# Token 0's softmax: a shift by each quarter's own maximum, with the quarters weighed afterwards by factors read back from DRAM

## The chip, the cores and the metric

The kernel runs as one program on one core of a Trainium2 chip. The metric is the device time of that core in microseconds (us), from a run that is not profiled. The compute engines are TensorE (PE in the rows; PEld is its weight load), VectorE (DVE), ScalarE (ACT) and GpSimd (POOL). SyncE (SP) issues most of the DMA transfers. Each engine works through its own list of instructions in order and waits on semaphores for the others.

## The reference

One transformer block over x of 8 batches x 1024 tokens x 256. Layer norm with a per-batch scale and shift, then attention with 16 heads of 16, then a gated addition; a second layer norm, an FFN with binarized weights, and a second gated addition. The attention is of two kinds. Tokens 1 to 1023 attend inside windows of 64, one window in every 128. Token 0 attends to all 1024 keys of its batch:

```python
qg = q[:, :G]                       # G = 1
gw = jnp.einsum('bghd,bshd->bhgs', qg, k) * scale
gp = jax.nn.softmax(gw, axis=-1)
gctx = jnp.einsum('bhgs,bshd->bghd', gp, v).reshape(b, G, e)
...
x = x + ga * _L0_attn_ref(h, ...)
h = _layernorm(x, axis=-1) * (1 + cb) + sb
x = x + gb * _L0_ffn_ref(h, ...)
```

The change concerns `gp`: how the maximum over all keys enters the softmax of token 0.

## The kernel before

There are two phases. The first handles attention, batch by batch; the second runs the FFN over 16 units of 512 tokens. Every engine has its order written out by hand in an `iteration(b, par)` of its own, called once for batch 0, in a hardware loop for batches 1 to 4 (`batches`), then unrolled for 5 and 6; batch 7 is `last_batch`. Batches are software-pipelined: iteration b handles batch b's windows, finishes batch b-1's output and projects batch b+1. From about 300 us on the FFN runs alone.

In an iteration the window scores come in four groups m = 0..3. TensorE writes them (`scores`, L634). VectorE takes row maxima and subtracts them (`shift_scores`, L1304 and L1310). ScalarE exponentiates (`exponentials`, L1105). VectorE sums and inverts (`invert_sums`, L1319 and L1323). TensorE turns the result (`turn_probs`, L648), and ScalarE copies it (`copy_turned`, L1141). TensorE waits in `scores` for the shift of the group before, and VectorE waits in `invert_sums` for the exponential, so the engines hand over to each other four times per batch. Early in its iteration VectorE also normalises half of batch b+1's rows (`normalise`, L1355), just when GpSimd adds a bias to the window rows (`add_win_bias`, L1853), which follows GpSimd's `spread_inverse` (L1822) and `add_out` (L1862).

Token 0 rides along. Its scores of one batch lie in `g_score`, with 128 partitions = 4 quarters of the keys x 32 padded heads, and 256 keys along the row. VectorE reduces each partition's own maximum (`global_max`, L1395). The maximum of a head lies in four partitions, so it takes two hops over TensorE:

```python
nc.tensor.matmul(small[0:1, 0:P], g_max[:], ident[:], ...)      # L706: onto one row
nc.tensor.matmul(small[:, P:P + 1], g_top[:], ones[0:1, 0:1], ...)  # L711: back to the partitions
```

Between them VectorE takes the maximum over quarters (`global_top`, L1401), and behind them it scales the result to the shift (`global_shift`, L1408), the first thing in its next iteration. ScalarE then exponentiates (`global_exp`, L1100). TensorE turns, mixes and flips the result (`global_turn`, `global_mix`, `global_flip`, L718 to L736), where the flip multiplies by `stacked`, which adds up a head's four quarters. `g_sums` keeps the sums of each batch; `spread_sums` uses all eight once in batch 7.

SyncE's list per iteration: store the rest rows of b-1 (`store_rest`, L454), load half of batch b+2 (`load_x_ln`, L431), wait until these stores have landed, load the rows of b (L436, L438) and the gate (L442), load the other half of b+3, store the window rows of b-1 (`store_win`, L448). In batch 0 it also loads 3 MB of FFN weights (`load_ffn_weights`, L466), between `load_x_ln` and the first `store_rest`.

## Time and profile before

| | us |
|---|---|
| median of 3 runs | 557.1 |
| lowest and highest run | 552.07, 560.32 |
| the profiled execution, its own time | 558.3 |
| its span, first to last instruction | 556.3 |
| mean granted TensorE clock in it | 0.981 of 2.4 GHz |

A row of a timeline gives the start of a group of equal instructions, its length, the engine and line of the kernel, and in brackets how long the engine was idle before it and who released it. Rows of a window give busy times of the engines in that stretch, the granted clock (1.00 is 2.4 GHz, 0.50 is 1.2 GHz) and the busy share of the 16 DMA engines.

### The profile page before, as it was taken

To read this page: it belongs to the slowest core of one execution; us is meant where nothing else is said; L and a number is where in the kernel's file an instruction comes from. 1 tells how busy PE (TensorE), PEld (TensorE's weight loads), DVE (VectorE), ACT (ScalarE), POOL (GpSimd) and SP (SyncE) were. 2 spreads that over 40 slices of the span, in tenths; PEclk is the share of its full clock that TensorE was granted. 3 is DMA by queue.
4 is the path that set the end of the run, shared out by engine and by line. 5 is a ranking of instruction groups with operands and counts; after the bars stand their busy time and mean duration, and the time that the engine had idled before them with its cause. 6 is when DMAs were issued, how large, how long until landed. Compare 5 with 4: busy or idle time off the path is not lost.

```text
span 556.3 us, 14084 instructions
## 1 busy us (share of the span) xinstructions
PE 513.2 (92%) x5104; PEld 436.4 (78%) x5104; DVE 438.4 (79%) x1051; ACT 376.3 (68%) x596; POOL 290.2 (52%) x268
## 2 busy tenths in 40 slices
PE   2796999899999997999896999999999999999997
PEld 2674787778778786877684789999998989999896
DVE  4669598959979898978896587788788888887862
ACT  1455796847878786888666466767776666766750
POOL 3104242664454455463455556766676666766743
PEclk9997999979999999999998899999999999999999
DMA  8633076442708071261513312122221122122112
GB/s 215 163 75 88 2 240 199 118 122 50 187 3 225 9 196 42 78 162 31 134 31 113 86 38 86 62 74 85 85 85 61 61 85 85 60 73 86 39 39 76
DMA packets 52198, 52.14 MB, mean 94 GB/s; under 512 B 3608, under 2 KB 51376, under 8 KB 52152
## 3 DMA queue, kind: packets, MB, share of 16 engines
q1 hardware_dynamic: 49800, 50.06, 31.3%
q10 hardware_dynamic: 2352, 1.47, 1.2%
q8 instruction: 29, 0.48, 0.4%
q14 instruction: 17, 0.14, 0.1%
HBM read 34.72 MB, written 16.79 MB: 93 GB/s over the span
## 4 chain that ended last, share of the span: by engine, by line
PE 58%; DVE 19%; issue 8%; DMA 7%; POOL 3%; ACT 3%; SPq 2%; DVEq 0%; POOLq 0%; ACTq 0%
PE bank L948 16%; PE bank L976 16%; DVE row_max L1304 4%; PE bank L684 3%; PE bank L634 3%; DVE row_sum L1319 3%; DMA x_pair<-x_between 2%; PE bank L574 2%; DVE prob L1310 2%; PE bank L576 2%; PE bank L575 2%; PE bank L927 2%; PE bank L648 2%; DVE x_n L1355 2%; DMA raw<-in_wmod 1%
## 5 line engine op out<-in xcount | busy, mean ns | idle before, releaser
L976 PE MATMUL bank<-signs,act_hi 128*128 128x256 f32 x512 | 121.0, 278 | 1.5 <-DVE attn_tmp L1694 1.1
L1234 ACT ACTIVATE bank<-bank,ffn_small 128x512 f32<-128x512 f32 x128 | 95.3, 754 | 37.5 <-PE bank L948 37.5
L976 PE MATMUL bank<-signs,act_lo 128*128 128x256 f32 x512 | 120.6, 278 | 0.0
L1686 DVE TENSOR_TENSOR act_lo<-bank,act_hi 128x512 fp32r<-128x512 f32 x128 | 86.8, 689 | 30.5 <-ACT bank L1234 28.4
L976 PEld LDWEIGHTS bank<-signs,act_hi 128*128 128x128 f32 x512 | 96.3, 188 | 4.7 <-DVE act_lo L1686 2.1
L976 PEld LDWEIGHTS bank<-signs,act_lo 128*128 128x128 f32 x512 | 96.3, 188 | 2.5
L1232 ACT ACTIVATE act_hi<-bank,ffn_small 128x512 fp32r<-128x512 f32 x68 | 53.3, 784 | 42.5 <-PE bank L948 42.5
L1949 POOL TENSOR_TENSOR y<-y,y_tmp 128x256 f32<-128x256 f32 x64 | 47.4, 740 | 30.7 <-DVE y_tmp L1705 30.2
L1684 DVE CAST act_hi<-bank 128x512 fp32r<-128x512 f32 x60 | 40.9, 682 | 22.0 <-ACT bank L1234 22.0
L1319 DVE TENSOR_REDUCE row_sum<-prob 128x16 f32<-128x1024 f32 x32 | 38.8, 1213 | 18.9 <-ACT prob L1105 18.7
L948 PE MATMUL bank<-h_hi,signs 128*128 128x512 f32 x128 | 52.6, 411 | 0.0
L1936 POOL TENSOR_TENSOR y<-x_pair,out_bias 128x1024 f32<-128x1024 f32 x16 | 38.4, 2400 | 27.1 <-DMA out<-y 27.0
L948 PE MATMUL bank<-f_h_hi,signs 128*128 128x512 f32 x128 | 51.8, 405 | 0.0
L948 PE MATMUL bank<-h_lo,signs 128*128 128x512 f32 x128 | 50.3, 393 | 0.0
L948 PE MATMUL bank<-f_h_lo,signs 128*128 128x512 f32 x128 | 50.2, 392 | 0.0
L634 PE MATMUL bank<-k_split,q_full 32*64 32x128 f32 x1024 | 36.9, 282 | 13.8 <-DVE prob L1310 13.8
L1813 POOL TENSOR_TENSOR rstd<-var_eps,neg_half 128x4 f32<-128x4 f32 x16 | 16.7, 1044 | 63.1 <-DVE var_eps L1346 63.1
L634 PEld LDWEIGHTS bank<-k_split,q_full 32*64 32x64 f32 x1024 | 29.1, 136 | 20.7 <-issue 14.0
L1141 ACT COPY prob_t<-bank 128x512 f32<-128x512 f32 x64 | 34.5, 591 | 13.8 <-PE bank L648 13.6
L1310 DVE TENSOR_TENSOR prob<-bank,row_max 128x512 f32<-128x512 f32 x64 | 41.2, 685 | 2.7
L1304 DVE TENSOR_REDUCE row_max<-bank 128x8 f32<-128x512 f32 x64 | 39.7, 661 | 2.0 <-PE bank L634 2.0
L1831 POOL TENSOR_TENSOR h_lo<-h_full,h_hi 128x512 fp32r<-128x512 f32 x14 | 17.9, 1275 | 40.1 <-ACT h_full L1055 39.6
(195 smaller groups left out, 1253.0 us busy)
## 6 DMA issues: line engine op xcount, KB each, us to landing
x_pair<-x_between SPq DMA_DIRECT2D x16, 512.0 KB, 3.9
out<-y SPq DMA_DIRECT2D x15, 512.0 KB, 3.0
x_pair<-in_x SPq DMA_DIRECT2D x24, 256.0 KB, 4.0
x_win<-in_x SPq DMA_DIRECT2D x16, 256.0 KB, 4.2
x_between<-x_win SPq DMA_DIRECT2D x16, 256.0 KB
x_rest<-in_x SPq DMA_DIRECT2D x8, 256.0 KB
x_between<-x_rest SPq DMA_DIRECT2D x8, 256.0 KB
f_gate_now<-gates_between SPq DMA_DIRECT2D x16, 128.0 KB, 3.7
```

What stands on the lines that cost most here:

```text
L634: done = nc.tensor.matmul(score[j2][64 * par:64 * par + 64, p * P:(p + 1) * P], q_full[rows, c, tok], k_split[rows, c, :, tok], start=True ...
L948: done = nc.tensor.matmul(hidden[f % 4][:], w1_sign[:, e, f * P:(f + 1) * P], h[par][:, e, :], start=e == 0 and h is f_hi, stop=e == EC - ...
L976: done = nc.tensor.matmul(result[t % 2][:, 0:E], a[par][:, f, t * P:(t + 1) * P], w2_sign[:, f, :], start=f == 0 and a is act_hi, stop=f = ...
L1232: nc.scalar.activation(act_hi[par][:, f, :], bank, ACT.Gelu, scale=alpha1[:, f:f + 1], bias=bias1[:, f:f + 1])
L1234: nc.scalar.activation(bank, bank, ACT.Gelu, scale=alpha1[:, f:f + 1], bias=bias1[:, f:f + 1]).then_inc(gelu_done, 1)
L1304: done = nc.vector.reduce_max(row_max[:, j2, :], rows[j2], AX)
L1310: done = nc.vector.tensor_tensor(prob[:, m % 2, j2 * 512:(j2 + 1) * 512].rearrange("q (s k) -> q s k", k=WIN), rows[j2], row_max[:, j2, :] ...
L1319: nc.vector.reduce_sum(row_sum[:, c, m % 2, :], prob[:, m % 2, :].rearrange("q (s k) -> q s k", k=WIN), AX).then_inc(dve_step, 1)
L1684: nc.vector.tensor_copy(act_hi[par][:, f, :], bank).then_inc(f_step, 1)
L1686: nc.vector.tensor_tensor(act_lo[par][:, f, :], bank, act_hi[par][:, f, :].bitcast(F32), ALU.subtract).then_inc(act_lo_ready, 1)
L1936: nc.gpsimd.tensor_tensor(y[:, par, :, :], x_in[:, par, :, :], out_bias[:].unsqueeze(1).broadcast_to([P, TT, E]), ALU.add).then_inc(y_star ...
L1949: nc.gpsimd.tensor_tensor(y[:, par, t, :], y[:, par, t, :], y_tmp[:, t % 2, :], ALU.add).then_inc(y_ready, 1)
```

## The change

Each of the four quarters is now shifted by its own maximum, so the exponential no longer needs the maximum of the head. `global_max` itself writes the shift `g_shift`. The maxima of the four quarters travel through a small DRAM tensor: `store_tops` writes `g_max` (128 values of 4 bytes), and `load_tops` reads the 32 x 4 table back four times, once onto each quarter's 32 partitions. VectorE then finds the head's maximum (`global_top`) and the difference, ScalarE turns that into a factor exp(scale x (own maximum - head's maximum)) (`global_factor`), and VectorE multiplies the sums and the matrix of the flip by it (`weigh_quarters`). Both hops over TensorE are gone.

```diff
+            def store_tops(b, par):
+                sp.wait_ge(g_max_ready, b + 1)
+                sp.dma_start(tops.rearrange("h (q a) -> q h a", a=1), g_max[:, par:par + 1],
+                             allow_slow_non_contiguous=True).then_inc(g_tops_stored, 16)
+            def load_tops(b):
+                sp.wait_ge(g_tops_stored, 16 * (b + 1))
+                for t in range(QUARTERS):
+                    sp.dma_start(g_tops[PAD * t:PAD * (t + 1), :], tops).then_inc(g_tops_loaded, 16)
...
             load_rows(0, 0)
+            store_tops(0, 0)
...
             def iteration(b, par):
                 if known_from(b, 1):
                     store_rest(b - 1)
+                load_tops(b)
                 if known_below(b, NB - 2):
                     sp.wait_ge(xn_ready[1], b + 2)
                     load_x_ln(b + 2, 1)
...
                     load_first_units()
+                if known_below(b, NB - 1):
+                    store_tops(b + 1, 1 - par)
                 if known_below(b, NB - 3):
...
-            def global_hop(b):
-                pe.wait_ge(g_max_ready, b + 1)
...
-                nc.tensor.matmul(small[0:1, 0:P], g_max[:], ident[:], start=True, stop=True).then_inc(small_full, 1)
-            def global_hop_back(b):
-                pe.wait_ge(small_free, small_use(b, HOP))
-                nc.tensor.matmul(small[:, P:P + 1], g_top[:], ones[0:1, 0:1], start=True, stop=True).then_inc(small_full, 1)
...
                 pe.wait_ge(small_free, small_use(b, MIX))
+                pe.wait_ge(g_weighed, b + 1)
...
-                act.wait_ge(small_free, small_use(b, HOP_BACK))
+                act.wait_ge(g_shift_ready, b + 1)
                 nc.scalar.activation(g_score[:], g_score[:], ACT.Exp, scale=SCALE, bias=g_shift[:],
                                      accum_out=g_sum[:, par:par + 1]).then_inc(g_exp_done, 1)
+            def global_factor(b, par):
...
                 copy_turned(b, 1)
+                global_factor(b)
                 take_keys(b + 1, 0)
...
+                nc.vector.reduce_max(g_max[:, par:par + 1], g_score[:], AX).then_inc(g_max_ready, 1)
+                dve.wait_ge(g_max_ready, b + 1)
+                nc.vector.tensor_scalar_mul(g_shift[:], g_max[:, par:par + 1], -SCALE).then_inc(g_shift_ready, 1)
+            def global_top(b, par):
+                dve.wait_ge(g_tops_loaded, 16 * QUARTERS * (b + 1))
+                nc.vector.reduce_max(g_top[:], g_tops[:], AX).then_inc(g_top_ready, 1)
+                dve.wait_ge(g_top_ready, b + 1)
+                nc.vector.tensor_tensor(g_diff[:], g_max[:, par:par + 1], g_top[:], ALU.subtract).then_inc(g_diff_ready, 1)
+            def weigh_quarters(b, par):
+                dve.wait_ge(g_factor_ready, b + 1)
...
+                nc.vector.tensor_tensor(g_sums[:, at], g_sum[:, par:par + 1], g_factor[:], ALU.mult)
+                nc.vector.tensor_scalar_mul(stacked_now[:], stacked[:], g_factor[:]).then_inc(g_weighed, 1)
...
-                global_shift(b)
...
                 invert_sums(b, 1)
+                global_top(b, par)
                 shift_scores(b, 2)
                 take_mix(b)
+                weigh_quarters(b, par)
...
-                global_top(b + 1)
                 invert_sums(b, 3)
...
             def last_batch():
-                global_shift(last)
...
-                take_turn(last, last_par)
-                spread_sums()
+                take_turn(last)
+                global_top(last, last_par)
                 shift_scores(last, 2)
...
                 take_mix(last)
+                weigh_quarters(last, last_par)
+                spread_sums()
```

SyncE's list at the start of the hardware loop (batch 1), before; `x_between` is the DRAM tensor of the stored rows, and the rows marked ISA are the register waits of the loop:

```order
L454 ISA [waits rest_added]
L454 DMA x_between<-x_rest 64x4x256
L454 ISA
L454 DMA x_between<-x_rest 63x4x256
L454 ISA
L454 DMA x_between<-x_rest 3x1x256
L499 REGISTER_ALU
L431 ISA [waits xn_ready1]
L431 DMA x_pair<-in_x 64x4x256
```

And now, at the same place:

```order
L466 ISA [waits rest_added]
L466 DMA x_between<-x_rest 64x4x256
L466 ISA
L466 DMA x_between<-x_rest 63x4x256
L466 ISA
L466 DMA x_between<-x_rest 3x1x256
L477 ISA
L479 DMA g_tops<-tops_between 32x4 [waits g_tops_stored]
L479 DMA g_tops<-tops_between 32x4 x3
L526 REGISTER_ALU
L443 ISA [waits xn_ready1]
L443 DMA x_pair<-in_x 64x4x256
```

Five small transfers per batch are new: the four loads here (one row and one row x3) stand behind the stores of the rest rows and ahead of the next `x_pair` load, and wait for the store of the maxima; that store stands further down, behind the gate.

VectorE's list in batch 0 from the second group's sums to the third group's shift, before:

```order
L1319 TENSOR_REDUCE row_sum<-prob 128x16 [waits exp_done]
L1323 RECIPROCAL row_inv<-row_sum 128x2x4x2 [waits dve_step]
L1304 TENSOR_REDUCE row_max<-bank 128x8 [waits score_full]
L1304 TENSOR_REDUCE row_max<-bank 128x8
L1310 TENSOR_TENSOR prob<-bank,row_max 128x512 [waits turned_full,dve_step]
L1310 TENSOR_TENSOR prob<-bank,row_max 128x512
L1420 COPY g_rows<-bank 128x256 [waits small_full]
```

And now:

```order
L1339 TENSOR_REDUCE row_sum<-prob 128x16 [waits exp_done]
L1343 RECIPROCAL row_inv<-row_sum 128x2x4x2 [waits dve_step]
L1423 TENSOR_REDUCE g_top<-g_tops 128x1 [waits g_tops_loaded]
L1425 TENSOR_TENSOR g_diff<-g_max,g_top 128x1 [waits g_top_ready]
L1324 TENSOR_REDUCE row_max<-bank 128x8 [waits score_full]
L1324 TENSOR_REDUCE row_max<-bank 128x8
L1330 TENSOR_TENSOR prob<-bank,row_max 128x512 [waits turned_full,dve_step]
L1330 TENSOR_TENSOR prob<-bank,row_max 128x512
L1442 COPY g_rows<-bank 128x256 [waits small_full]
```

The wait for the loaded maxima stands between the second group's sums and the third group's row maxima, with two new instructions behind it.

VectorE's list where batch 0 ends and the loop begins, before:

```order
L1346 TENSOR_TENSOR var_eps<-var_eps,mean_var 128x4 [waits dve_step]
L1401 TENSOR_REDUCE g_top<-bank 1x128 [waits small_full]
L1319 TENSOR_REDUCE row_sum<-prob 128x16 [waits exp_done]
L1323 RECIPROCAL row_inv<-row_sum 128x2x4x2 [waits dve_step]
L65 UNCONDITIONAL_BRANCH
L65 ISA
L1408 TENSOR_SCALAR g_shift<-bank 128x1 [waits small_full]
L1301 REGISTER_ALU
L1304 TENSOR_REDUCE row_max<-bank 128x8 [waits score_full]
```

And now:

```order
L1366 TENSOR_TENSOR var_eps<-var_eps,mean_var 128x4 [waits dve_step]
L1339 TENSOR_REDUCE row_sum<-prob 128x16 [waits exp_done]
L1343 RECIPROCAL row_inv<-row_sum 128x2x4x2 [waits dve_step]
L65 UNCONDITIONAL_BRANCH
L65 ISA
L1324 TENSOR_REDUCE row_max<-bank 128x8 [waits score_full]
```

The reduction of `g_top` from PSUM ahead of the last sums is gone, and so is the scaling of `g_shift` ahead of the next batch's first row maxima.

## Rows read from the trace of the kernel before

**Rows 1.** The page: each engine's busy time, share of the span and instructions.
```profile
PE 513.2 (92%) x5104; PEld 436.4 (78%) x5104; DVE 438.4 (79%) x1051; ACT 376.3 (68%) x596; POOL 290.2 (52%) x268
```

**Rows 2.** Timeline of TensorE in batch 4: start us, us, engine, line, operation, [idle before].
```profile
161.34 0.38 PE L706 MATMUL bank<-ident,g_max 128*1 128x128 f32 x2
161.66 1.99 PE L684 MATMUL bank<-w_o,ctx_full 128*128 128x256 f32 x8
...
182.92 1.10 PE L634 MATMUL bank<-k_split,q_full 32*64 32x128 f32 x32 [0.48 <-DVE prob L1310]
```

**Rows 3.** Timeline of VectorE in batch 4, same columns.
```profile
162.85 1.22 DVE L1319 TENSOR_REDUCE row_sum<-prob 128x16 f32<-128x1024 f32 x1 [0.41 <-ACT prob L1105]
164.10 0.25 DVE L1323 RECIPROCAL row_inv<-row_sum 128x16 f32<-128x16 f32 x1
...
165.39 0.16 DVE L1408 TENSOR_SCALAR g_shift<-bank 128x1 f32<-128x1 f32 x1 [0.40 <-PE bank L711]
165.47 1.28 DVE L1304 TENSOR_REDUCE row_max<-bank 128x8 f32<-128x512 f32 x2
...
168.09 2.13 DVE L1355 TENSOR_SCALAR x_n<-x_pair,mean_var,rstd 128x256 f32<-128x256 f32 x4
...
184.96 1.22 DVE L1319 TENSOR_REDUCE row_sum<-prob 128x16 f32<-128x1024 f32 x1 [1.76 <-ACT prob L1105]
```

**Rows 4.** Line 1355: times, ns min/median/max, first and last start, form.
```profile
L1355 DVE TENSOR_SCALAR x_n<-x_pair,mean_var,rstd x36: 399/406/2452, 11.6 to 232.7; 128x256 f32<-128x256 f32 x36
```

**Rows 5.** Timeline of GpSimd in batch 4, same columns.
```profile
166.69 2.41 POOL L1853 TENSOR_TENSOR x_win<-x_win,gated_bias 128x1024 f32<-128x1024 f32 x1
```

**Rows 6.** Timeline of VectorE in batch 2.
```profile
103.02 3.98 DVE L1355 TENSOR_SCALAR x_n<-x_pair,mean_var,rstd 128x256 f32<-128x256 f32 x4
```

**Rows 7.** Timeline of GpSimd in batch 2.
```profile
103.78 2.41 POOL L1853 TENSOR_TENSOR x_win<-x_win,gated_bias 128x1024 f32<-128x1024 f32 x1
```

**Rows 8.** Timeline of VectorE in batch 7.
```profile
263.63 1.22 DVE L1319 TENSOR_REDUCE row_sum<-prob 128x16 f32<-128x1024 f32 x1 [1.94 <-ACT prob L1105]
...
268.62 0.29 DVE L1477 TENSOR_TENSOR g_spread<-g_sums,stacked 128x128 f32<-128x128 f32 x1
...
276.09 1.29 DVE L1304 TENSOR_REDUCE row_max<-bank 128x8 f32<-128x512 f32 x2 [1.63 <-PE bank L634]
```

**Rows 9.** Timeline of VectorE in batch 0.
```profile
40.39 0.67 DVE L1401 TENSOR_REDUCE g_top<-bank 1x128 f32<-1x512 f32 x1
```

**Rows 10.** Timeline of ScalarE in batch 4, same columns.
```profile
182.04 1.45 ACT L1062 ACTIVATE k_split<-bank,bias_kh,head_half 128x512 f32<-128x512 f32 x2 [0.53 <-PE bank L576]
```

**Rows 11.** DMA issues: what, engine, count, KB each, median us to landing.
```profile
gate_now<-gates_between SPq DMA_DIRECT2D x8, 128.0 KB, 3.7
...
ffn_small<-in_b SPq DMA_DIRECT2D x1, 128.0 KB, 8.6
```

**Rows 12.** Timeline of SyncE's DMA issues between batches 0 and 2.
```profile
79.30 2.85 SPq L454 DMA_DIRECT2D x_between<-x_rest  x3
82.45 2.70 SPq L431 DMA_DIRECT2D x_pair<-in_x  x4
88.24 1.48 SPq L436 DMA_DIRECT2D x_win<-in_x  x2
```

**Rows 13.** Windows in batch 1: stretch, length, busy of PE, PEld, DVE, ACT, POOL, PEclk, DMA share, GB/s.
```profile
86.00:88.00 2.00, 1.79 (x24) 1.32 (x25) 1.75 (x4) 1.47 (x3) 1.39 (x2) 1.00 0.71 245
```

**Rows 14.** Timeline of VectorE where batch 1 inverts its second sums.
```profile
84.74 0.25 DVE L1323 RECIPROCAL row_inv<-row_sum 128x16 f32<-128x16 f32 x1
```

**Rows 15.** Timeline of TensorE at the same place.
```profile
87.61 1.10 PE L634 MATMUL bank<-k_split,q_full 32*64 32x128 f32 x32 [0.21 <-DVE prob L1310]
```

**Rows 16.** Timeline of TensorE in batch 2.
```profile
111.34 1.98 PE L634 MATMUL bank<-k_split,q_full 32*64 32x128 f32 x32 [2.28 <-DVE prob L1310]
```

**Rows 17.** Windows of 1 us in batch 2, first and last of 8 at a reduced clock.
```profile
111.00:112.00 1.00, 0.66 (x13) 0.69 (x17) 1.00 (x4) 1.00 (x3) 0.93 (x2) 0.69 0.82 252
...
118.00:119.00 1.00, 1.00 (x17) 0.28 (x13) 0.97 (x2) 0.71 (x1) 0.00 (x0) 0.89 0.69 183
```

More of the change, by code:

```diff
@@ L224, in adaln_block @@
         g_score = sb("g_score", [P, L // QUARTERS])
-        g_max = sb("g_max", [P, 1])
-        g_top = sb("g_top", [1, P])
+        g_max = sb("g_max", [P, 2])
+        g_tops = sb("g_tops", [P, QUARTERS])
+        g_top = sb("g_top", [P, 1])
+        g_diff = sb("g_diff", [P, 1])
+        g_factor = sb("g_factor", [P, 1])
+        stacked_now = sb("stacked_now", [P, H])
         g_shift = sb("g_shift", [P, 1])
@@ L350, in adaln_block @@
         g_max_ready = sem("g_max_ready")
+        g_shift_ready = sem("g_shift_ready")
+        g_tops_stored = sem("g_tops_stored")
+        g_tops_loaded = sem("g_tops_loaded")
+        g_top_ready = sem("g_top_ready")
+        g_diff_ready = sem("g_diff_ready")
+        g_factor_ready = sem("g_factor_ready")
+        g_weighed = sem("g_weighed")
         g_exp_done = sem("g_exp_done")
@@ L385, in adaln_block @@
         G_TURNED, G_QUERIED, G_DIRECTED, G_SUMMED, G_VALUED, G_PROJECTED = range(1, 7)
-        HOP, HOP_BACK, TURN, MIX = range(1, 5)
+        TURN, MIX = range(1, 3)
         WIN_STORES, REST_STORES = 2, 3
@@ L848, in iteration @@
                 project_v(b, 0)
-                if isinstance(b, int) and b == 0:
-                    global_hop(0)
                 project_v(b, 1)
-                if isinstance(b, int) and b == 0:
-                    global_hop_back(0)
                 scores(b, 1)
@@ L884, in iteration @@
                 scores(b + 1, 0)
-                global_hop(b + 1)
                 if prev:
@@ L1203, in last_batch @@
                 copy_turned(last, 1)
+                global_factor(last)
                 exponentials(last, 2)
@@ L1389, in gate_out, with global_max @@
                                         gate_now[:, par, :].unsqueeze(1).broadcast_to([P, 2, E]), ALU.mult).then_inc(free, 1)
-            def global_max(b):
+            def global_max(b, par):
                 n, bank, nth = ring_use("G", b)
                 dve.wait_ge(stage_free[bank], nth)
-                nc.vector.reduce_max(g_max[:], g_score[:], AX).then_inc(g_max_ready, 1)
-            def global_top(b):
-                dve.wait_ge(small_full, small_use(b, HOP))
-                by_head = small[0:1, 0:P].rearrange("a (t h) -> a h t", h=PAD)
-                nc.vector.reduce_max(g_top[:].rearrange("a (r h) -> a r h", h=PAD),
-                                     by_head.unsqueeze(1).broadcast_to([1, QUARTERS, PAD, QUARTERS]),
-                                     AX).then_inc(small_free, 1)
@@ L1405, in global_shift @@
-            def global_shift(b):
-                dve.wait_ge(small_full, small_use(b, HOP_BACK))
-                nc.vector.tensor_scalar_mul(g_shift[:], small[:, P:P + 1], -SCALE).then_inc(small_free, 1)
-            def take_turn(b, par):
+                nc.vector.reduce_max(g_max[:, par:par + 1], g_score[:], AX).then_inc(g_max_ready, 1)
+                dve.wait_ge(g_max_ready, b + 1)
+                nc.vector.tensor_scalar_mul(g_shift[:], g_max[:, par:par + 1], -SCALE).then_inc(g_shift_ready, 1)
@@ L1799, in _ @@
                                            ALU.mult).then_inc(gates_ready, 1)
-            global_top(0)
             statistics(1, 1)
```

26 lines of the change are left out of this document (14 added, 12 removed).

## The prediction

> **What bounds the kernel now.** I read the page first. TensorE is busy for 92% of the span, VectorE for 79% [rows 1]. That would suggest that taking matmuls off TensorE pays. The timelines of one steady batch say something else. The first 300 us are a relay: each engine is nearly full, and what sets the period is who hands over to whom. In batch 4 TensorE starts the fourth group of scores only after VectorE has shifted the third, having waited 0.48 us for it [rows 2]. VectorE in turn waits 0.41 us for the last exponential [rows 3], which ScalarE can start only after TensorE's key projection. So the path is: VectorE's shift, TensorE's scores and projections, ScalarE's exponential, VectorE's sums (162.85), then VectorE through the next batch up to its third shift.
>
> Within that path one more thing matters. VectorE begins to normalise at 168.09 and needs 2.13 us, to 170.22 [rows 3], though the median instruction of this line takes 0.406 us and the longest 2.452 us [rows 4]. GpSimd adds its bias from 166.69 to 169.10 [rows 5]. So VectorE's end lies 1.12 us behind GpSimd's. In batch 2 the same pair runs from 103.02 to 107.00 on VectorE and from 103.78 to 106.19 on GpSimd [rows 6, 7]: there VectorE had begun, and one of its instructions was held through nearly all of GpSimd's. I read both as VectorE being held until GpSimd's instruction ends.
>
> **The change, part by part.**
>
> *The hops.* Each removed hop frees TensorE for about 0.32 us (161.34 to 161.66, [rows 2]), 0.64 us a batch with two. In the steady batches these lie behind the key projection and ahead of the value projections, where TensorE runs ahead of VectorE and later waits for it; the gain ends in that wait. In batch 7 it counts: VectorE waits 1.94 us for an exponential [rows 8], which hangs on ScalarE's copies of the value projections, behind both hops. Gain there 0.6 us.
>
> *The shift on VectorE.* `global_shift` waited 0.40 us for a hop; its own time shown is 0.16 us, and the next instruction starts 0.08 us behind it [rows 3]. Both go: 0.48 us. But VectorE would then only reach `normalise` at 167.6 instead of 168.09, with GpSimd still adding until 169.10 [rows 5], and GpSimd's start follows the reciprocal at 164.10, ahead of the removed wait. So VectorE leaves at 170.22 as before. Gain 0 in batches 2 to 6. Were the two not in each other's way, it would be 5 x 0.48 = 2.4 us. The Trainium skill ("SBUF — State Buffer", "Who interferes with whom") says that VectorE in its two-port modes and GpSimd take a shared port pair as an exclusive lock, and the later one blocks for the whole instruction. The trace agrees; by that rule the gain is 0, without it the 2.4 us.
>
> *`g_top` from PSUM.* 0.67 us less on VectorE [rows 9]. In the steady batches VectorE waits behind it anyway (0.41 us, [rows 3]) and the new shift, about 0.25 us including the wait for its own maximum, takes part of its place. Gain 0. In batch 0 it stands ahead of the statistics that start the chain: gain 0.6 us.
>
> *The new `global_top`.* Two tiny instructions with a wait on the first between them, on the path between the second sums and the third shift. Each costs at least the 0.08 us by which `g_shift` held up its successor, and at most its full 0.16 us plus a gap, for which I allow as much again. Bounds 0.2 and 0.6 us; I take 0.35, near the lower rows since the operands are as small. The copy of the sums (0.07 us estimated, like `g_shift`) goes. Net 0.28 us in each of batches 2 to 6: 1.4 us. This is uncovered: TensorE waits 0.48 us for this very shift.
>
> *Factor and weighing.* ScalarE's factor on one element a partition fits the 0.53 us that it waits for TensorE anyway [rows 10]. VectorE's two weighings fit the 1.76 us that it waits for the third exponential [rows 3]. Gain and loss 0. If the factor came late, ScalarE's key copies and the third exponential would be queued behind it, then VectorE's sums. In batch 7 there is no such wait: the weighing and the moved `g_spread` (0.29 us) now stand where VectorE would start at 276.09, and its wait there (1.63 us) ends on TensorE at that moment, while the factor comes only after ScalarE's copy of the second group. Cost 0.35 us.
>
> *SyncE's five transfers.* In the steady batches the maxima are stored some 10 us ahead, and the loads are issued shortly after the batch's start, several us before `global_top`. A median of 3.7 us to landing [rows 11] fits, so no wait. **Batch 1 differs.** The 3 MB of FFN weights are in the queue ahead. `load_tops(1)` can be issued only when the three stores are out, at 79.30 + 2.85 = 82.15, and takes at most the 2.70 us that the next four issues took [rows 12]. The wait for those stores ended at 88.24 [rows 12], 6.1 us after the last of them was issued; a load issued just ahead of them took 8.6 us [rows 11]; the DMA engines were still busy for 0.71 of 86 to 88 [rows 13]. VectorE is ready at 84.74 + 0.25 = 84.99 [rows 14]. Lower bound: no wait at all. Upper: 82.15 + 2.70 + 8.6 = 93.5, a wait of 8.5 us. I take a landing at 87.3, somewhat ahead of the stores' 88.24 since nothing has to be written to DRAM: a wait of 2.3 us. Behind it stand VectorE's third shift, TensorE's fourth scores and ScalarE's factor with the key copies.
>
> *What this wait sets off.* TensorE had waited 0.21 us there [rows 15]; now 0.21 + 2.3 + 0.35 = 2.9 us. In batch 2 an idle time of 2.28 us [rows 16] was followed by 8 windows at a reduced clock, from 0.69 through 0.50 to 0.89 [rows 17]; (1 - clock) summed over them is 0.31 + 6 x 0.5 + 0.11 = 3.4 us of lost TensorE time. So I expect the 1.2 GHz level in batch 1 now: +3.4 us. But with everything 6 us late, batch 2's pair meets as in the other batches. In batch 2 VectorE spent 3.98 us on `normalise` against 2.13 us, because GpSimd came late from its gate load: -1.8 us. TensorE's 2.28 us idle time shrinks by that, and the clock does not fall there: -3.4 us.
>
> **Sum**, against the profiled execution's own 558.3 us: batch 0 -0.6; batch 1 +2.3 + 0.35 + 3.4; batch 2 -1.8 - 3.4; steady batches +1.4; batch 7 -0.6 + 0.35. Together +1.4: 559.7 us. The median of the runs, 557.1, lies 1.2 us below the profiled execution, so I predict 558.5 us.
>
> **Rivals.**
>
> *A: the late load costs almost nothing.* The maxima land by 85.5, a wait of 0.5 us. The Trainium skill ("DMA: Bandwidth & Descriptors", "Latency and other measured facts") gives at most 2 us for an access to HBM under high load; by it an estimate for the landing is 85.5 to 87. For it in the rows: the table is tiny. Against: everything issued around it took over 6 us. TensorE then idles about 1 us, its clock stays up in batch 1, batch 2 starts only slightly later than before, and that is enough to shrink its idle time: batch 1 +0.9, batch 2 -3.4, GpSimd's part unchanged. Sum: -0.6 + 0.9 - 3.4 + 1.4 - 0.25 = -2.0, so 555 us.
>
> *B: both clock falls.* The wait comes to 4 to 6 us, TensorE's clock falls in batch 1, and batch 2 keeps its late GpSimd and its own fall. +1.4 + 2 to 4 for the wait, + 1.8 + 3.4: 565 to 569 us. For it: the bound of 93.5.
>
> *C, on the slower side: every batch waits.* The store is 128 single elements and the four loads read 16-byte rows, for which no row here has a price. If such a load took over 8 us, from its issue around 171 to where `global_top` stands around 180, VectorE would wait in every batch, and TensorE's idle time would bring the 3.4 us of lost clock with it: with 2 us of wait, 5.4 us in each of 5 batches, 27 us, about 585 us. It decides from 8 us on. Against: 3.7 us for 128 KB.
>
> *D: the path is freed.* If VectorE is not held by GpSimd, the 2.4 us above are gained, together with A's: 552 to 553 us. It would still be within 2%.
>
> **How the numbers follow.** Forecast 0.52, A 0.22, B 0.13, C 0.05, D 0.08. The range reaches from D's 553 to the middle of B, 567. About 2% is what a measurement of this kernel can tell from no change: its own runs spread from 552.07 to 560.32. Over 2% slower means above 568.2: C and the top of B, 0.06. Over 2% faster means below 546: no case reaches it, 0.01. Same 0.93.
>
> **What would show it.** In the profile after: on VectorE in batch 1 a wait ahead of `g_top`, released by the DMA of `g_tops`, of 1.5 to 3.5 us, and in no other batch one above 0.5 us; TensorE idle about 3 us at that place, then windows at 0.50; in batch 2 `normalise` near 2.1 us and no window below 1.00; `normalise` of the other batches still ending 1.12 us behind GpSimd's addition; in batch 7 the exponential 0.6 us earlier. The forecast is wrong if batch 1 shows no wait, if the low clock stays in batch 2, or if steady batches wait for the maxima.

## Result and profile after

The changed kernel takes 567.35 us (median of 4 runs, 566.43 to 569.01) against 557.45 us before (4 runs): a ratio of 1.0188 with a 95% interval of 1.0148 to 1.0229. That is slower; the interval reaches from below 2% to above it. It is also 0.35 us above the range predicted. Here and below a ratio compares fast runs alone, those less than 1.5% above the fastest run of the same kernel; a median and a spread count all runs. The profiled execution took 566.69 us (span 564.7) against 558.3 (span 556.3). So 8.4 us have to be found. The totals of the page do not show them:

```profile
PE 511.9 (91%) x5072; PEld 437.2 (77%) x5072; DVE 439.5 (78%) x1067; ACT 375.8 (67%) x604; POOL 289.8 (51%) x268
```

Against [rows 1] 32 matmuls are gone, yet TensorE is busy for only 1.3 us less, and VectorE for 1.1 us more. Comparing the same instruction of both traces, batch by batch, shows where the time goes. The first six places are where VectorE starts to normalise.

| place | before | after | later by |
|---|---|---|---|
| batch 1 | 73.40 | 71.22 | -2.2 |
| batch 2 | 103.02 | 110.02 | +7.0 |
| batch 3 | 137.87 | 141.57 | +3.7 |
| batch 4 | 168.09 | 171.72 | +3.6 |
| batch 5 | 198.23 | 201.50 | +3.3 |
| batch 6 | 230.83 | 233.47 | +2.6 |
| first FFN unit's statistics | 246.99 | 250.95 | +4.0 |
| statistics of the first unit after attention | 302.30 | 306.56 | +4.3 |
| end of the span | 556.3 | 564.7 | +8.4 |

Three things stand out: 9.2 us lost in batch 1, 3.3 us returned in batch 2, and 4.1 us lost in the FFN, whose code the change does not touch. The other two steps of the table say less. Batch 1 begins 2.2 us earlier, but this start lies anywhere from 70.51 to 73.43 us in the profiles of all the runs below. And 1.6 us are lost between batch 6 and the unit after attention, a stretch of 71.1 to 73.6 us in the fifteen profiles whose clock stays up between 232 and 290 us.

**Batch 1.** The timelines of VectorE, TensorE and ScalarE, and the two longest pieces of the chain of waits at this place:

```profile
90.04 0.16 DVE L1423 TENSOR_REDUCE g_top<-g_tops 128x1 f32<-128x4 f32 x1 [6.87 <-DMA g_tops<-tops_between]
90.23 0.16 DVE L1425 TENSOR_TENSOR g_diff<-g_max,g_top 128x1 f32<-128x1 f32 x1
```

```profile
93.09 1.98 PE L663 MATMUL bank<-k_split,q_full 32*64 32x128 f32 x32 [7.48 <-DVE prob L1330]
```

```profile
90.42 0.20 ACT L1119 ACTIVATE g_factor<-g_diff 128x1 f32<-128x1 f32 x1 [5.75 <-DVE g_diff L1425]
```

```profile
71.67 5.73 SPq L491
84.36 5.66 DMA g_tops<-tops_between
```

SyncE's own issues there:

```profile
71.67 5.73 SPq L491 DMA_DIRECT2D raw<-in_w1t  x1
77.44 2.03 SPq L491 DMA_DIRECT2D ffn_small<-in_b  x2
79.86 2.24 SPq L466 DMA_DIRECT2D x_between<-x_rest  x3
82.22 2.66 SPq L479 DMA_DIRECT2D g_tops<-tops_between  x4
```

VectorE waits 6.87 us for the maxima. The loads were issued from 82.22 to 84.88, as predicted, but the last one took 5.66 us to land. ScalarE waits 5.75 us for the difference that its factor needs. TensorE waits 7.48 us where it waited 0.21 us in [rows 15], and its clock falls while it waits. Three stretches of 2 us in batch 1 and one in batch 2 (columns as in [rows 13]):

```profile
90.00:92.00 2.00, 0.00 (x0) 0.00 (x0) 1.79 (x5) 1.57 (x4) 0.00 (x0) 0.71 0.68 183
92.00:94.00 2.00, 0.91 (x16) 0.91 (x20) 1.58 (x5) 1.37 (x2) 0.00 (x0) 0.50 1.02 233
94.00:96.00 2.00, 2.00 (x24) 1.51 (x19) 1.81 (x3) 0.13 (x1) 0.00 (x0) 0.50 0.70 163
...
119.00:121.00 2.00, 2.00 (x6) 1.59 (x5) 0.93 (x8) 0.51 (x1) 1.83 (x2) 0.50 0.55 159
```

**Batch 2.** The low clock came there too, although TensorE waited less than before [rows 16]. The second row is GpSimd's: it was in time now, as it was not in [rows 6, 7]. VectorE began to normalise at 110.02 and took 2.69 us:

```profile
116.97 1.10 PE L663 MATMUL bank<-k_split,q_full 32*64 32x128 f32 x32 [1.14 <-DVE prob L1330]
```

```profile
109.19 2.40 POOL L1875 TENSOR_TENSOR x_win<-x_win,gated_bias 128x1024 f32<-128x1024 f32 x1
```

**A steady batch** is a little shorter than before. VectorE in batch 4, beside [rows 3]:

```profile
167.05 1.22 DVE L1339 TENSOR_REDUCE row_sum<-prob 128x16 f32<-128x1024 f32 x1 [0.70 <-ACT prob L1123]
...
171.72 2.68 DVE L1375 TENSOR_SCALAR x_n<-x_pair,mean_var,rstd 128x256 f32<-128x256 f32 x4
...
183.75 0.10 DVE L1423 TENSOR_REDUCE g_top<-g_tops 128x1 f32<-128x4 f32 x1
183.90 0.16 DVE L1425 TENSOR_TENSOR g_diff<-g_max,g_top 128x1 f32<-128x1 f32 x1
183.99 1.29 DVE L1324 TENSOR_REDUCE row_max<-bank 128x8 f32<-128x512 f32 x2
...
188.94 1.22 DVE L1339 TENSOR_REDUCE row_sum<-prob 128x16 f32<-128x1024 f32 x1 [1.69 <-ACT prob L1123]
```

```profile
170.89 2.39 POOL L1875 TENSOR_TENSOR x_win<-x_win,gated_bias 128x1024 f32<-128x1024 f32 x1
```

VectorE starts to normalise 4.67 us behind the start of its sums, instead of 5.24 us, but it leaves at 174.40, again 1.12 us behind GpSimd's end at 173.28. What the removed shift saved is given back as 2.68 us instead of 2.13 us. In the last row its wait for the third exponential is nearly as long as before, 1.69 us for 1.76.

**The FFN.** The costliest group of the page, first of the kernel before, then of the changed one:

```profile
L976 PE MATMUL bank<-signs,act_hi 128*128 128x256 f32 x512 | 121.0, 278 | 1.5 <-DVE attn_tmp L1694 1.1 <-DVE act_lo L1686 0.4
```

```profile
L989 PE MATMUL bank<-signs,act_hi 128*128 128x256 f32 x512 | 125.0, 283 | 1.5 <-DVE attn_tmp L1717 1.1 <-DVE act_lo L1709 0.4
```

This group is half of the FFN's second matmuls (`signs` times `act`; the "down" matmuls below). Its busy time grows by 4.0 us, with unchanged waits. The statistics of successive units start 15.95 us apart (407.16, 423.10, 439.06) instead of 15.63 us.

### The profile page after: what moved, and what is told of

The parts are those of the page before. It is cut to its first block, busy times and chain, and to the rows that moved or that the text cites. A ratio compares the mean times of both kernels' runs of the same rounds, so it can differ in the third digit from the quotient of the medians.

```text
span 564.7 us, 14090 instructions
## 1 busy us (share of the span) xinstructions
PE 511.9 (91%) x5072; PEld 437.2 (77%) x5072; DVE 439.5 (78%) x1067; ACT 375.8 (67%) x604; POOL 289.8 (51%) x268
## 4 chain that ended last, share of the span: by engine, by line
PE 58%; DVE 18%; issue 9%; DMA 4%; ACT 4%; SPq 3%; POOL 3%; DVEq 0%; POOLq 0%; ACTq 0%
PE bank L989 19%; PE bank L961 18%; DVE row_max L1324 4%; DVE row_sum L1339 4%; PE bank L663 3%; DVE prob L1330 3%; DVE x_n L1375 3%; PE bank L713 2%; PE bank L603 2%; PE bank L940 2%; PE bank L604 2%; PE bank L605 2%; PE bank L677 2%; SPq L491 2%; DMA raw<-in_wmod 1%
## 5 line engine op out<-in xcount | busy, mean ns | idle before, releaser
L989 PE MATMUL bank<-signs,act_hi 128*128 128x256 f32 x512 | 125.0, 283 | 1.5 <-DVE attn_tmp L1717 1.1
L989 PE MATMUL bank<-signs,act_lo 128*128 128x256 f32 x512 | 125.0, 282 | 0.0
L989 PEld LDWEIGHTS bank<-signs,act_hi 128*128 128x128 f32 x512 | 97.5, 190 | 4.6 <-DVE act_lo L1709 2.1
L989 PEld LDWEIGHTS bank<-signs,act_lo 128*128 128x128 f32 x512 | 97.6, 191 | 2.6
L1835 POOL TENSOR_TENSOR rstd<-var_eps,neg_half 128x4 f32<-128x4 f32 x16 | 16.7, 1043 | 57.1 <-DVE var_eps L1366 50.2
L1935 POOL TENSOR_TENSOR rstd<-var_eps,neg_half 128x4 f32<-128x4 f32 x16 | 16.3, 1018 | 42.5 <-DVE var_eps L1684 42.3
```

Source lines behind the costliest of these rows:

```text
L989: done = nc.tensor.matmul(result[t % 2][:, 0:E], a[par][:, f, t * P:(t + 1) * P], w2_sign[:, f, :], start=f == 0 and a is act_hi, stop=f = ...
```

## Experiments

**1. The FFN weights behind the maxima.** SyncE's list is turned so that an iteration ends with the stores and loads that began the next one; in batch 0 the weights come behind them.

```diff
             def iteration(b, par):
-                if known_from(b, 1):
-                    store_rest(b - 1)
-                load_tops(b)
...
+                if known_below(b, NB - 1):
+                    store_rest(b)
+                    load_tops(b + 1)
                 if isinstance(b, int) and b == 0:
                     load_ffn_weights()
...
```

> The changed kernel with one thing moved: in batch 0 the five transfers of the FFN weights are issued behind the three stores of batch 0's rows and the loads of batch 1's maxima, instead of ahead of them. All else is in the same order. Theory 1 (the 6.87 us for which VectorE waits ahead of g_top in batch 1 come from the 3 MB of weights queued ahead, and with them the clock fall of batch 1): the wait falls below 1 us, no window below 1.00 in batch 1, and the first unit's statistics (250.95 us in the changed kernel, 246.99 in the one before) start at 245 to 247.5; the run takes 4 to 6 us less than the changed kernel's. Theory 2 (the store of single elements or the 16-byte rows are what is slow, wherever they stand): the wait stays above 4 us and the time does not move. A third way: the loads of batch 1's rows and of the gate now come later behind the weights, GpSimd's addition in batch 2 later still, and what is won in batch 1 is lost in batch 2.

570.64 us (567.39 to 576.97, 4 runs), ratio 1.0232 [1.0136, 1.0328]: nothing gained. The third way came true. VectorE no longer waits in batch 1, and the clock stays up there, but in batch 2 VectorE waits for GpSimd's `rstd`, which is queued behind the gate, and the clock falls there. (A row at the end of the window that was asked for counts only the instructions up to it; so the second one.)

```profile
85.05 0.10 DVE L1424 TENSOR_REDUCE g_top<-g_tops 128x1 f32<-128x4 f32 x1
...
108.66 4.79 DVE L1376 TENSOR_SCALAR x_n<-x_pair,mean_var,rstd 128x256 f32<-128x256 f32 x3 [5.68 <-POOL rstd L1836]
```

```profile
103.71 0.73 POOL L1860 TENSOR_TENSOR gated_bias<-bias_w,gate_now 128x256 f32<-128x256 f32 x1 [16.19 <-DMA gate_now<-gates_between]
```

The gate took 10.6 us to land instead of 3.5 us. So the weights delay what SyncE issues right behind them; moving them back by one place only chose another victim.

**2. The same move in the kernel before.**

> The kernel before with the same move: the FFN weights behind the three stores of batch 0's rows. It tells what the move itself is worth without any maxima. If the move costs or gives nothing: 557.5 us, with the low clock in batch 2 as before. If the gate and the rows of batch 1, which come behind the weights either way, are what makes batch 2 late, it stays there: -0.5 to +1 us. If the stores' earlier start brings these loads forward: the low clock of batch 2 goes and with it up to 5 us.

557.97 us, ratio 1.0002 [0.9965, 1.0038]: no change. GpSimd stays late in batch 2 (`normalise` 5.13 us), and the low clock stays.

**3. The weights behind the gate of batch 1.** The same turn, further: `ahead` holds all from `store_rest` to `load_gate` (`load_tops`, `load_x_ln` and `load_rows` between them), so these come ahead of the weights.

```diff
-            def iteration(b, par):
+            def ahead(b, par):
...
+
+            def iteration(b, par):
...
+                if known_below(b, NB - 1):
+                    ahead(b + 1, 1 - par)
                 if isinstance(b, int) and b == 0:
                     load_ffn_weights()
...
```

> The changed kernel with the FFN weights issued still later: behind all that SyncE issues for batch 1 (stores, the loads of the maxima, of the rows and of the gate). In the run with the weights only behind the maxima, VectorE no longer waited in batch 1, but the gate of batch 1 landed 10.6 us after its issue instead of 3.5, and what was won was lost in batch 2. Theory 1 (both delays are the queue behind the 3 MB of weights): no wait above 1 us ahead of g_top in batch 1, the gate lands before 96, normalise in batch 2 takes 2.7 us, no window below 1.00 between 60 and 130 us, and the first unit's statistics start at 242 to 245 us; with the addresses of the changed kernel 559 to 562 us. Theory 2 (the weights now delay the maxima or the rows of batch 2 instead): a wait of over 1 us at g_top or at the statistics in batch 2 or 3, and 565 us or more. Theory 3 (the low clock comes at a certain place in the run whatever the engines wait for): it stays, and 564 us.

558.32 us (10 runs), ratio 1.0021 [0.9992, 1.0050], 9 us less than the changed kernel. VectorE, GpSimd and a window of it:

```profile
83.08 0.10 DVE L1428 TENSOR_REDUCE g_top<-g_tops 128x1 f32<-128x4 f32 x1
```

```profile
88.47 0.73 POOL L1864 TENSOR_TENSOR gated_bias<-bias_w,gate_now 128x256 f32<-128x256 f32 x1 [2.92 <-DMA gate_now<-gates_between]
```

```profile
90.00:95.00 5.00, 5.00 (x115) 3.96 (x114) 4.73 (x13) 2.48 (x5) 2.37 (x1) 1.00 1.07 371
```

No wait for the maxima, `normalise` in batch 2 at 2.69 us, and no low clock between 60 and 130 us, with the DMA engines as full as ever. From `normalise` of batch 1 to that of batch 2 it takes 29.91 us instead of 38.80. This settles batch 1: 8.9 us, of which 6.9 us is the wait and the rest fits the clock that fell in it. Batch 2 is another 0.9 us shorter without its low clock. The first unit's statistics start at 240.41 instead of 250.95, earlier than I expected; 0.8 us of these 10.5 arise only behind the start of batch 6. Theory 2 (a new wait in batch 2 or 3) did not show. Experiments 1 and 3 show that the 3 MB ahead of a load make it late. Whether that is the order within SyncE's queue or the DMA engines, busy with the 3 MB, they do not tell apart: no run issues the small loads from another queue.

**4. The same in the kernel before.**

> The kernel before with the same move of the FFN weights, behind batch 1's rows and gate. Theory 1: batch 1's gate lands earlier, GpSimd adds its bias to batch 1's first half before VectorE begins to normalise in batch 2, which takes 2.1 us instead of 3.98, and the low clock of batch 2 goes: 552 to 555 us against 558.5. Theory 3 (the low clock does not hang on GpSimd's lateness): it stays, 556 to 558 us.

555.11 us against 557.44, ratio 0.9977 [0.9946, 1.0008]. The low clock of batch 2 is gone from the profile, as theory 1 has it, but the median gains 2.3 us where I expected at least 3.5, and the interval reaches to no gain at all. The other profiles say why: the kernel before does not pay for the fall in batch 2 in every execution. Nine profiled executions have its attention code (experiments 2 and 4 with another order of SyncE's transfers, the others with shifted tiles or unchanged). TensorE's idle time at the place of [rows 16] and its clock between 110 and 120 us:

| TensorE idle, us | clock |
|---|---|
| 0.55 (this run), 1.77, 1.90, 2.09 | stays at 1.00 |
| 2.28, 2.59, 2.98, 3.13, 3.79 | falls to 0.50 |

TensorE waits the longer there, the later GpSimd's 128 KB gate load lands, and from `normalise` of batch 2 to that of batch 3 it takes 30.3 to 31.4 us in the first row's profiles and 33.5 to 36.0 us in the second's. A low clock avoided in batch 2 can still come later: in the profiles with 1.90 and 2.09 us it fell around 208 us. The unchanged kernel varies in the same way, as its 30 executions run beside this one have a mean clock from 0.975, at 559.06 and 559.47 us, to 0.987, at 553.65 us.

**5. Addresses.** The change took 512 bytes a partition from `g_top` and added 192 for other tiles, so every tile from `g_shift` on lies 320 bytes lower, the FFN's too. Two runs turn that alone around.

```diff
         stacked_now = sb("stacked_now", [P, H])
+        sb("pad", [P, 80])
```

> The changed kernel with an unused tile of 320 bytes a partition behind stacked_now, so that g_shift and every tile behind it, the FFN's among them, has the SBUF address that it had in the kernel before. The FFN phase, whose code the change does not touch, took 4.1 us longer in the changed kernel (a pair of loop units 31.92 us against 31.26). Theory 1 (addresses): the loop's pair takes 31.2 to 31.4 us again and the run is 3.5 to 4.5 us faster, about 563. Theory 2 (place of the instructions in the program, number of semaphores, or chance from run to run): the pair stays at 31.9 and the time at 567.

```diff
-        g_top = sb("g_top", [1, P])
+        sb("pad", [P, 48])
...
+        g_top = sb("g_top", [1, P], F32, early)
         early.close()
```

> The kernel before with g_top moved behind the last early tile and a 192-byte tile in its place, so that g_shift and every tile behind it lies 320 bytes lower, as in the changed kernel; the instructions are the same. Theory 1 (addresses): the FFN's pair of units takes 31.9 us and the run 4 us more, 561 to 562. Theory 2: 31.26 us and 557.5.

Padded, the changed kernel took 563.15 us, ratio 1.0091 [1.0059, 1.0122]; the kernel before, shifted, 561.07 us, 1.0062 [1.0025, 1.0099]. The same group of down matmuls in the two, in that order:

```profile
L990 PE MATMUL bank<-signs,act_hi 128*128 128x256 f32 x512 | 120.7, 278 | 1.4 <-DVE attn_tmp L1718 1.0 <-DVE act_lo L1710 0.4
```

```profile
L977 PE MATMUL bank<-signs,act_hi 128*128 128x256 f32 x512 | 125.0, 283 | 1.5 <-DVE attn_tmp L1695 1.1 <-DVE act_lo L1687 0.4
```

The addresses decide, in both directions: 278 ns and 15.63 us a unit with the old ones, 283 ns and 15.95 us with the new ones, whichever program runs. From the unit that starts at about 300 us to the end, the five profiles with 15.95 or 15.96 us a unit take 258.1 to 259.4 us, and the nine with 15.63 us take 253.1 to 254.7. So the FFN's 4.1 us are this.

**6. Which addresses.** The kernel before with an unused tile of 224, 64, 128 or 512 bytes (56, 16, 32 or 128 columns in the diff) ahead of `g_shift`; once the 64 bytes ahead of `signs` instead; and the changed kernel of experiment 3 with 320 bytes ahead of `act_hi_0`.

```diff
+        sb("pad", [P, 56])
         g_shift = sb("g_shift", [P, 1])
```

> The kernel before with an unused tile of 224 bytes ahead of g_shift: the FFN's act tiles, whose addresses are 288 modulo 512 in the kernel before and 480 in the changed one, then stand at 0 modulo 512. If a row of 512 bytes that TensorE reads as weights costs by the lines that it straddles, an aligned one costs least: the unit takes less than 15.63 us, down to 15.3, and the run is up to 4 us faster than before. If there are only two levels: 15.63 or 15.95 us, and 558.5 or 562 to 563 us.

> The kernel before with an unused tile of 64 bytes ahead of g_shift. So far the FFN's unit took 15.63 us with the act tiles 64 bytes past a multiple of 128 relative to w2_sign (which stands at 50400 and has not moved), 15.95 us with them on such a multiple, and 15.91 us at 32 past it. If that distance, modulo 128, is what counts: it is 0 here, and the unit takes 15.95 us. If the 4 us hang on something coarser (512 bytes or more): 15.63 us, as 64 bytes more change it little.

> The same with 128 bytes. By the distance modulo 128: 64 again, as in the kernel before, and 15.63 us a unit. By a coarser pattern (modulo 256 or 512, where the distance is now 192): 15.9 us.

> The kernel before with the 64 bytes ahead of the tile signs, so that signs and every tile behind it move together: the distance from w2_sign to the act tiles stays as before, their own addresses are those of the run with 64 bytes ahead of g_shift. If the two operands of a down matmul are in each other's way by their distance: 15.63 us. If the address of the act tiles alone counts: the same as in that run.

> The changed kernel with the weights behind batch 1's gate and the unused 320 bytes placed directly ahead of act_hi_0: the act tiles, f_h and y stand where they stood in the kernel before, and the tiles from g_shift to y_tmp, x_n, q_full and k_split among them, stay 320 bytes lower. If the FFN's 4 us hang on the tiles that the matmuls read: a unit takes 15.63 us and the run 554 to 556 us. If they hang on y_tmp, out_scale or the gates: 15.95 us and 558 to 560 us.

> The kernel before with an unused tile of 512 bytes ahead of g_shift. If the pattern of the addresses repeats after 512 bytes or a divisor of it: 15.63 us a unit, as in the kernel before. If it is coarser or if every address other than the old one costs: 15.75 to 15.96 us.

The mean unit of each profile:

| tiles from `g_shift` on moved by, bytes | unit, us |
|---|---|
| 0; +512; and -320 with `act_hi_0` and all behind it at the old place | 15.63 |
| +64, with `signs` moved as well | 15.77 |
| +128 | 15.89 |
| +224 (`act` at a multiple of 512) | 15.91 |
| -320; +64 | 15.95; 15.96 |

The +224 took 561.91 us (9 runs); the others ran once: 562.14 (+64), 561.64 (+128), 559.56 (with `signs`), 557.05 (+512) and, for the changed kernel with its weights moved, 552.87. The cost hangs on the tiles from `act_hi_0` on (`act`, `f_h` of the odd units, `y`), not on those of attention or on `y_tmp`, and 512 bytes bring the old value back. My guess of a distance modulo 128 fell: +128 should have been 15.63. So did the guess that an aligned row costs least. Neither the distance to `signs` nor the tiles' own address explains all rows: the two runs with `act` at +64 differ by 0.19 us. The rule stays open; the old place may well be the best by luck.

**7. Both mends together.** The diff of experiment 3 and the 320 bytes of experiment 5.

> Both mends of the changed kernel together: weights behind batch 1's gate, and the unused 320 bytes that give every tile behind its old address. If the two are independent: the time of the run with the weights moved less 4.3 us, 555 to 558 us; compared with the kernel before with the same move, it tells what the change itself is worth: by the steady batches' periods (30.03 us against 30.24) it should be within 2 us of it, either way.

554.14 us (10 runs), ratio 0.9931 [0.9901, 0.9960]: this version is faster than the kernel before, as the interval says, though by 1% at most. Against the kernel before with the same move (555.11 us, 0.9977) the change itself gains 1.0 us by the medians and 2.6 us by the ratios, and the two intervals overlap, so that gain is not shown by the times. The profile of version 7 has a new low clock, in batch 3, behind an idle time of TensorE of 1.22 us; the clock had been full there since 56 us.

**8. The hops back.** To version 7 two matmuls a batch are added on TensorE where the hops stood; nothing reads their results.

```diff
                 scores(b + 1, 0)
+                global_hop(b + 1, 1 - par)
...
                 project(b + 1, "Q1", WQ, 1)
+                global_hop_back()
```

> The changed kernel with both mends (weights behind batch 1's gate, 320 bytes of padding; 554.1 us), and with two matmuls back on TensorE in each batch where the hops stood, of the same shapes, whose results nobody reads; VectorE and ScalarE keep the changed program. Theory 1 (as in the prediction: the hops lie in slack of TensorE except in batch 7): the steady batches' period stays at 30.0 us, batch 7 ends 0.3 to 0.6 us later, and the time moves by less than 1 us. Theory 2 (TensorE's saved 0.64 us a batch is what makes the steady batches 0.2 us shorter than before, although global_top stands on VectorE): the period goes to 30.3 to 30.6 us and the time to 556 to 558 us.

558.08 us, ratio 1.0009 [0.9966, 1.0052], against 0.9931 [0.9901, 0.9960]: the intervals just part, and the period goes to 30.46 us (below). Theory 2 holds.

**9. Without `global_top`.** Version 7 without VectorE's pair. It takes the quarter's distance from the head's maximum as zero, so it leaves the weighing out of the result.

```diff
                 dve.wait_ge(g_tops_loaded, 16 * QUARTERS * (b + 1))
-                nc.vector.reduce_max(g_top[:], g_tops[:], AX).then_inc(g_top_ready, 1)
-                dve.wait_ge(g_top_ready, b + 1)
-                nc.vector.tensor_tensor(g_diff[:], g_max[:, par:par + 1], g_top[:], ALU.subtract).then_inc(g_diff_ready, 1)
```

> The changed kernel with both mends (554.1 us) and without VectorE's two instructions of global_top: it still waits for the maxima, but the quarter's distance from the top is a constant zero, so this kernel leaves the weighing by the true maxima out of the computation; ScalarE's factor and the two weighings stay. Theory 1 (the prediction: the pair is on the path, uncovered, 0.28 us a batch and more): the steady batch's period falls from 29.77 to 29.5 us and the time by 1.5 to 2.5 us. Theory 2 (what the first two traces suggest: VectorE's 1.69 us wait for the third exponential covers it, since TensorE's own work sets that exponential): the period stays within 0.1 us and the time within 1 us.

549.80 us (7 runs), ratio 0.9915 [0.9870, 0.9959]. In the ratio that is 0.9 us less than version 7, below the 1.5 us I expected at least, and the intervals overlap widely. The period is sharper. VectorE between two starts of `normalise` (batch 4 to 5), in four fences: the kernel before with the move, version 7, with the hops, and without `global_top`.

```profile
162.68 2.13 DVE L1360 TENSOR_SCALAR x_n<-x_pair,mean_var,rstd 128x256 f32<-128x256 f32 x4
...
187.71 1.22 DVE L1324 TENSOR_REDUCE row_sum<-prob 128x16 f32<-128x1024 f32 x1 [0.41 <-ACT prob L1110]
192.85 2.22 DVE L1360 TENSOR_SCALAR x_n<-x_pair,mean_var,rstd 128x256 f32<-128x256 f32 x4
```

```profile
163.00 2.68 DVE L1381 TENSOR_SCALAR x_n<-x_pair,mean_var,rstd 128x256 f32<-128x256 f32 x4
...
188.19 1.22 DVE L1345 TENSOR_REDUCE row_sum<-prob 128x16 f32<-128x1024 f32 x1 [0.54 <-ACT prob L1129]
192.77 2.47 DVE L1381 TENSOR_SCALAR x_n<-x_pair,mean_var,rstd 128x256 f32<-128x256 f32 x3
```

```profile
162.59 2.68 DVE L1398 TENSOR_SCALAR x_n<-x_pair,mean_var,rstd 128x256 f32<-128x256 f32 x4
...
188.48 1.22 DVE L1362 TENSOR_REDUCE row_sum<-prob 128x16 f32<-128x1024 f32 x1 [1.10 <-ACT prob L1146]
193.05 2.13 DVE L1398 TENSOR_SCALAR x_n<-x_pair,mean_var,rstd 128x256 f32<-128x256 f32 x2
```

```profile
160.26 2.68 DVE L1381 TENSOR_SCALAR x_n<-x_pair,mean_var,rstd 128x256 f32<-128x256 f32 x4
...
185.20 1.22 DVE L1345 TENSOR_REDUCE row_sum<-prob 128x16 f32<-128x1024 f32 x1 [0.28 <-ACT prob L1129]
189.78 2.77 DVE L1381 TENSOR_SCALAR x_n<-x_pair,mean_var,rstd 128x256 f32<-128x256 f32 x4
```

The windows asked for end at 195 us, so the last rows of the second and third fences count only the instructions up to there; the starts are not touched by that. The periods are 30.17, 29.77, 30.46 and 29.52 us. So a batch gains 0.69 us by the hops' removal and pays 0.25 us for `global_top`. With the hops on TensorE in both, the rest of the change alone adds 0.29 us, from 30.17 to 30.46. The periods from batch 2 to 3 and from 5 to 6 give 0.70 and 0.76 us for the hops, 0.24 and 0.29 us for the pair. The period from 3 to 4 is no measure: it is 31.8 us in version 7, by its low clock, and 31.7 with the hops.

Where the 0.69 us act is seen on GpSimd and VectorE in batch 4, first without the hops, then with them:

```profile
170.31 2.61 POOL L1859 TENSOR_TENSOR h_lo<-h_full,h_hi 128x512 fp32r<-128x512 f32 x2 [5.75 <-ACT h_full L1074]
172.57 0.37 DVE L1370 TENSOR_SCALAR neg_mean<-mean_var 128x4 f32<-128x4 f32 x1
```

```profile
170.67 2.61 POOL L1876 TENSOR_TENSOR h_lo<-h_full,h_hi 128x512 fp32r<-128x512 f32 x2 [6.52 <-ACT h_full L1091]
172.30 1.01 DVE L1387 TENSOR_SCALAR neg_mean<-mean_var 128x4 f32<-128x4 f32 x1
```

In both, VectorE's tiny `neg_mean` ends 0.02 or 0.03 us behind GpSimd's `h_lo`, as `normalise` does behind another instruction of GpSimd. And `h_lo` waits for ScalarE's `h_full`, which stands in ScalarE's list behind the copies of TensorE's value projections, and these stand in TensorE's list behind both hops. With the hops `neg_mean` takes 1.01 us instead of 0.37, all that follows on VectorE up to its third shift is late by some 0.6 us, and with it TensorE's fourth scores, the key projection behind them and the fourth exponential: VectorE waits 1.10 us for it instead of 0.54. In batches 3 to 5 `neg_mean` takes 0.90 to 1.11 us in every profile with the hops and 0.21 to 0.49 us in every one without. That the 0.69 us go this way is read from the timelines; no run moves `h_lo` alone.

## Why the prediction was wrong

The forecast (one clock fall moved, 558.5 us) did not happen. Three steps failed: the wait for the late load was taken as 2.3 us and is 6.87; the low clock of batch 2 was to go and stayed, which I had named as a sign of being wrong; and the FFN was put at nothing without a reason and costs 4.1 us. From place to place of the table in the section on the result:

| stretch | predicted, us | measured, us |
|---|---|---|
| up to batch 1 | -0.6 | -2.2 |
| batch 1 to 2 | +6.05 | +9.2 |
| batch 2 to 3 | -4.9 | -3.3 |
| batch 3 to 6 | +0.84 | -1.1 |
| batch 6 to the unit after attention | 0.0 | +1.6 |
| the rest of the FFN | 0 | +4.1 |

Rival B's 565 to 569 us are close to 567.35, but by luck. Its long wait and its two clock falls came, but not its late GpSimd in batch 2, and some 4 us come from a cause in none of the cases: without it, in the padded kernel, the time is 563.15 us. Its own sum also gives 566 to 568 us from the median of the runs, and 569 only from the slower profiled execution, so that the upper end of my range, 567, was near B's end and not in its middle.

- **The wait for the late load** was the step that failed in attention. "I take a landing at 87.3" was held against an issue ending at 84.85, which came true (84.88); the landing came at 90.0. The term of +2.3 us measured 6.87 us, also above rival B's 4 to 6 us. The bound of 8.5 us held. I had set the tiny loads ahead of the stores' 88.24 because they write nothing to DRAM. But SyncE, which waits for the stores ahead of its load of `x_win`, issued that at 89.08, so the stores, issued first, had landed by then, and the maxima landed behind them. Moving the 3 MB away took the wait to nothing. By the Trainium skill ("DMA: Bandwidth & Descriptors", "Latency and other measured facts") HBM access costs 2 us at high load, from which I estimated 85.5 to 87; the trace has 5.66 us from issue to landing, and the measurement decides.
- **The clock fall of batch 1** came as predicted, at 0.50. Its +3.4 us were too much, because part of the low clock fell into the wait itself: it began at about 91 us, TensorE started again at 93.09 and ran slow to 97.7, and batch 1 cost 9.2 us in all, 6.9 of it the wait.
- **Batch 2**: GpSimd met VectorE in time, as predicted (`normalise` 2.69 us, about -1.3 us for -1.8). The low clock stayed, at 0.82 and 0.84 over 10 us instead of 0.64 and 0.68: the -3.4 us became about half, though TensorE's idle time had shrunk to 1.14 us as I wanted. In the padded kernel, with nearly the same wait (1.11 us), batch 2 had no low clock and batch 1 had more of it. Why it comes so late in one execution and not in the other is open.
- **The hops** were costed at no gain in the steady batches, "the gain ends in that wait". That was wrong: 0.69 us a batch, as the run with the hops back shows. TensorE's later waits are for VectorE's shift, and VectorE itself hangs on TensorE's value projections, by way of ScalarE's `h_full` and GpSimd's `h_lo`. So there was no slack in that wait. For batch 7 I had 0.6 us, and it stays open: from the first unit's statistics to the next, version 7 takes 33.47 us and the run with the hops back 35.15, but the kernel before, with its hops, takes 33.68 and the changed kernel, without them, 34.07. For batch 0 I had 0.6 us too. The changed kernel begins batch 1 2.2 us earlier, but the run with the hops back begins it earliest of all, at 70.51, with half the low clock around 50 us; so that is open as well.
- **`global_top`** at 0.35 us less a copy, 0.28 us a batch and uncovered: right, 0.25 and 0.29 us by two runs.
- **The removed shift** at no gain: right. VectorE leaves `normalise` 1.12 us behind GpSimd in both kernels. The Trainium skill's exclusive lock ("SBUF — State Buffer", "Who interferes with whom") gives just this, and the trace agrees.
- **Factor, weighings, later loads**: right in the steady batches, where VectorE never waits for the maxima. In batch 7 it waits 0.47 us for them.
- **The FFN** was not in the sum at all. I took unchanged code for unchanged time; the new tiles moved the operands of 1024 matmuls: +4.1 us.

## What to carry over

Look at what stands in a DMA queue ahead of a new small load, and do not let it land before its neighbours because it is small: 512 bytes behind 3 MB took 5.66 us. Bulk loads that are needed much later belong behind everything that the next batch waits for, and moving them past only the first victim makes another. Before you write that a gain on one engine "ends in a wait", follow that wait through the other engines: here it led back to the engine itself. When a change alters the size of any tile, keep the addresses of the tiles behind it or compare a stretch whose code is unchanged, or a layout effect of some us is put down to the change.

## What the hardware showed beyond that

The 1024 down matmuls took 278 to 283 ns each (mean), depending on where their operands lie in SBUF; 64 bytes are enough for it, and over the FFN it is 4.1 us, 0.7% of the kernel. The clock's fall to 1.2 GHz in batch 2 came in five of nine executions with the same attention code, with the landing of one transfer; that batch took 33.5 to 36.0 us with it and 30.3 to 31.4 us without. At that place it went with idle times of 2.28 us and more, and not with 2.09 and less. But the idle time just ahead does not tell it alone: in the changed kernel the clock fell also behind 1.14 us, some 20 us after a fall, and in version 7 behind 1.22 us, some 80 us after one.
